# Linear attention on fp32 matmuls without operand splits, in a macaron transformer block

## The chip, the cores and the metric

One core of a Trainium2 chip runs the whole block. The metric is the device time of one execution in microseconds. The kernel before has a median of 711.12 us over 3 runs (710.69 to 712.21).

## What is computed

A macaron block on x of 16 x 256 tokens (4096 rows) with 128 features, all in fp32:

```
x = x + 0.5 * ffn(layernorm(x))
x = x + attention(layernorm(x))
x = x + 0.5 * ffn(layernorm(x))
```

The FFN is a mixture of 16 experts (width 64, four chosen per token in two of four groups) and a shared expert. The attention is linear, with 16 heads of 8 features, 64 random features per head, within each batch of 256 tokens:

```
q, k, v = x @ w_qkv.T                       # per head: 256 x 8
q' = exp(q @ rf.T / 8 - |q|);  k' likewise  # per head: 256 x 64
kv  = k'.T @ v                              # 64 x 8
den = q' @ sum_n k'                         # 256
out = (q' @ kv) / (den + 1e-6)
y   = out @ w_out.T + b_out
```

## The kernel before

The kernel is written engine by engine: each of the five engines has its own list of instructions, in the order in which it runs them, and semaphores (names such as `exp_done`, `kv_ready`) are the only ties between them. No planner orders the work; what stands behind a waiting instruction on its engine waits too.

There are three stages: FFN 1 over 8 chunks of 512 tokens, attention over 16 rows of 256 tokens (one batch each), FFN 2 over 8 chunks. The order inside attention is given by one function `row(a)` on each engine; rows 0 and 1 are written out, a hardware loop runs the middle, the last ones are written out. A row works on several batches at once: on TensorE, row `a` makes features and kv of batch `a`, o of batch `a-1`, the projection of batch `a-2`, the stacks of batch `a+1` and the q/k/v product of batch `a+2`.

To reach near-fp32 accuracy on the faster fp32r matmuls, an operand is split into a rounded high part and a low part (value minus high part), and two or three passes are added. One batch goes through these steps:
- `qkv_product` (L1423): tokens stationary, 384 columns of w_qkv, a true fp32 matmul, into the PSUM banks T0 and T1. ScalarE copies them to `qkv` (`qkv_copy`, L634).
- `stack_hi` (ScalarE), `stack_lo` (VectorE, L1075), `squares_and_dup` (GpSimd, L469 and L475), `norms` (ScalarE, L652 and L654) and `norm_parts` (VectorE, L1100 and L1102) build `stack`: per group of four heads 104 columns, namely high, low and high part again of q or k, and the norms. `transpose_stack` (L1436) turns it; `stack_copy` on ScalarE (T0, L659) and VectorE (T1, L1106) brings it to `qk_r`.
- `k_unit` (L1460) and `q_unit` (L1469): fp32r matmuls that give the exponents, 512 columns a unit, four units each; ScalarE takes Exp into `exp_k` (L667) and `exp_q` (L680).
- k' is split: high part on ScalarE (`k_hi_part`), low part on VectorE (`k_lo_part`, L1112). v is split on VectorE (`v_parts`, L1084 and L1085). `kv_product` (L1483) has v (high and low side by side, with a column of ones) stationary and k' moving, 16 fp32r passes of 256 columns.
- `kv_copy` (ScalarE), `transpose_kv` (L1499), `kv_sums` (L1140, L1146) and `kv_parts` (L1156 to L1162, VectorE) fold the result, mask it and split it.
- q' is split on GpSimd (`q_split`, L487 and L490). `o_product` has kv stationary (128 columns) and q' moving: 24 fp32r passes of 256 columns (L1261 to L1263).
- `o_copy`, `transpose_o` (L1522), `divide` (VectorE, L1119 to L1124), `transpose_on` (L1529), `on_copy`, `projection` (L1535), `add_projection` (VectorE, L1130), `bias` (GpSimd).

The layer norm of a later batch (`att_stats`, `ln_apply`) stands between these on VectorE. Where FFN 2 begins, VectorE also does the routing of its first chunk, and the first combine matmul (L1362) waits for it.

Of the kernel before, what the change touches and what calls it, by code (L numbers as in the profile page):

```python
# [50 lines left out]
SLOT = 16  # L51
BT = 2 * P
ROWS = TOKENS // BT
DIAG = P + 2 * SLOT
# [13 lines left out]
K_CREDIT = 4  # L68
QF_CREDIT = 4
KV_CREDIT = 1  # L70
KV_COPY_CREDIT = 1
KV_TR_CREDIT = 2
O_CREDIT = 2
O_COPY_CREDIT = 1
# [7 lines left out]
V_STEPS = 2  # L82
KV_STEPS = 4
# [3 lines left out]
ALL_CONSTS = ROUTE_CONSTS + 7  # L87
# [3 lines left out]
def macaron_kernel(nc, x, wall, gate_k, gate_b, wqkv, wout, b_out, rft, pair_sel, norm_sel, out):  # L91
# [3 lines left out]
    with ExitStack() as ctx:  # L95
# [70 lines left out]
        qkv = sb("qkv", [P, 2, 3 * H])  # L166
# [7 lines left out]
        v_r = sb("v_r", [P, 2, QG, P], F32R)  # L174
        exp_k = sb("exp_k", [P, 2 * 1024])
        exp_q = silu_g[:].rearrange("p b n -> p (b n)")

        k_lo = x_hi[:, 0:2048]
        q_lo = x_hi[:, 2048:4096]
        k_hi = x_lo[:, 0:2048]  # L180
        q_hi = x_lo[:, 2048:4096]
        kv_t = sb("kv_t", [P, 4 * BT])
        kv_tmp = sb("kv_tmp", [P, 2, 4, 2 * SLOT])
        kv_sum = sb("kv_sum", [P, 2, 4, 2 * SLOT])
        kv_own = sb("kv_own", [P, 2, 4, 2 * SLOT])
        head_mask = sb("head_mask", [P, 2 * SLOT])
        kv_hi = sb("kv_hi", [P, 2, 4 * DIAG], F32R)
        kv_lo = sb("kv_lo", [P, 2, 4 * DIAG], F32R)
        o_sb = sb("o_sb", [P, CT])
        den = sb("den", [P, 2 * HEADS])  # L190
# [16 lines left out]
        qk = qkv[:, :, 0:2 * H].rearrange("p t (g d) -> p t g d", g=2 * QG)  # L207
# [18 lines left out]
        v_step = sem("v_step")  # L226
        kv_step = sem("kv_step")
# [35 lines left out]
        qkv_copied = sem("qkv_copied")  # L263
        squares_ready = sem("squares_ready")
        n2_ready = sem("n2_ready")
        ln_ready = sem("ln_ready")
        norm_split = sem("norm_split")
        norm_ready = sem("norm_ready")
        stack_ready = sem("stack_ready")
# [7 lines left out]
        k_hi_done = sem("k_hi_done")  # L277
        k_lo_done = sem("k_lo_done")
        q_hi_done = sem("q_hi_done")
        q_lo_done = sem("q_lo_done")  # L280
        kv_ready = sem("kv_ready")
        kv_copied = sem("kv_copied")
        kv_tr_ready = sem("kv_tr_ready")
        kv_tr_read = sem("kv_tr_read")
        kv_split = sem("kv_split")
# [19 lines left out]
        sel_raw = kv_t  # L305
# [13 lines left out]
        def attention(eng, row, loop_end=ROWS - 2):  # L319

            row(0)
            row(1)
            with eng.Fori(2, loop_end) as a:
                row(a)
            for a in range(loop_end, ROWS - 2):
                row(a)
# [54 lines left out]
        def _(pool):  # L384
# [115 lines left out]
            def row(a):  # L500
                if has(a, 1):
                    squares_and_dup(a + 1)
# [1185 lines left out]
```

## Time and profile before

| | |
|---|---|
| median of 3 runs | 711.12 us (710.69 to 712.21) |
| profiled execution, its span | 710.5 us, 13025 instructions |
| TensorE matmul busy | 609.3 us (86%), 3264 instructions |
| TensorE weight load busy | 487.2 us (69%) |
| VectorE busy | 597.9 us (84%), 1572 instructions |
| ScalarE busy | 431.1 us (61%), 756 instructions |
| GpSimd busy | 404.9 us (57%), 426 instructions |
| mean granted TensorE clock | 0.992 |

The span runs from the first to the last instruction on the core; the whole time is some 0.6 us longer. Busy time is a union over an engine's instructions. Matmuls are pipelined: the time from the start of one to the start of the next is shorter than the duration of one, so the first counts for what TensorE can do. A matmul of true fp32 operands shows as two weight loads and two matmul records, one of fp32r operands or a transpose as one. Tile names in the rows are those of the program; `x_hi<-exp_k,x_lo` is the low part of k' and `x_hi<-silu_g,x_lo` that of q', because these parts live in buffers of the FFN, as q' itself does (`silu_g`). PSUM tile pY is also called T2 in the code.

### The profile page before, as it was taken

How to read it: one execution, taken by the hardware profiler on the slowest of the kernel's cores; microseconds unless marked ns; L12 is line 12 of the kernel's file. 1: busy time of each engine (PE TensorE's matmuls, PEld its weight loads, DVE VectorE, ACT ScalarE, POOL GpSimd, SP SyncE). 2: the span in 40 equal slices, each digit the busy share in tenths (PEclk: the TensorE clock that was granted, in tenths of full speed). 3: DMA queues.
4: the chain of work that ended last, by engine and by line, in shares of the span. 5: the costliest groups of instructions: out<-in, count | busy, mean ns of one | idle time of the engine just before them, and what ended most of it. 6: DMA issues, size and time to landing. Idle time of an engine off the chain costs nothing.

```text
span 710.5 us, 13025 instructions
## 1 busy us (share of the span) xinstructions
PE 609.3 (86%) x3264; PEld 487.2 (69%) x3264; DVE 597.9 (84%) x1572; ACT 431.1 (61%) x756; POOL 404.9 (57%) x426
## 2 busy tenths in 40 slices
PE   2689999999989778788888888877889999999997
PEld 1467777877867567676777677676667777777875
DVE  3898889889886689888999988988799889889873
ACT  4355664665655567677776676675455664665653
POOL 3455446545546566777677677776145545545554
PEclk9999999999999899999999999999999999999999
DMA  5200000000000000000000000000000000000000
GB/s 189 80 1 1 1 0 0 0 0 0 0 1 0 1 1 1 0 0 0 0 0 0 0 0 0 0 1 0 1 0 1 15 15 15 0 15 15 1 16 30
DMA packets 5882, 7.17 MB, mean 10 GB/s; under 512 B 856, under 2 KB 5344, under 8 KB 5856
## 3 DMA queue, kind: packets, MB, share of 16 engines
q1 hardware_dynamic: 5424, 5.10, 2.3%
q10 hardware_dynamic: 432, 1.77, 0.7%
q8 instruction: 11, 0.18, 0.1%
q14 instruction: 15, 0.12, 0.1%
HBM read 4.77 MB, written 2.10 MB: 10 GB/s over the span
## 4 chain that ended last, share of the span: by engine, by line
PE 38%; DVE 37%; issue 12%; POOL 7%; ACT 2%; DVEq 2%; DMA 1%; POOLq 0%; ACTq 0%
DVE x_hi L1112 5%; POOL gated_lo L437 5%; DVE xn L795 5%; DVE stack L1075 4%; PE pC L1362 3%; PE pG L1261 3%; PE pG L1263 2%; PE pG L1262 2%; PE pU L1263 2%; PE pU L1261 2%; PE pU L1262 2%; PE pY L1261 2%; PE pY L1263 2%; PE pY L1262 2%; DVE stats L782 2%
## 5 line engine op out<-in xcount | busy, mean ns | idle before, releaser
L437 POOL TENSOR_TENSOR gated_lo<-gated,gated_hi 128x512 fp32r<-128x512 f32 x144 | 185.1, 1290 | 194.8 <-ACT gated_hi L538 193.7
L600 ACT ACTIVATE silu_g<-pG 128x512 f32<-128x512 f32 x128 | 76.3, 596 | 88.2 <-PE pG L1263 85.1
L538 ACT ACTIVATE gated_hi<-gated 128x512 fp32r<-128x512 f32 x144 | 90.7, 630 | 58.7 <-DVE gated L1000 54.9
L964 DVE TENSOR_TENSOR weighted<-pC,silu_g 128x512 f32<-128x512 f32 x128 | 87.3, 682 | 34.4 <-PE pC L1362 16.1
L490 POOL TENSOR_TENSOR x_hi<-silu_g,x_lo 128x512 fp32r<-128x512 f32 x64 | 87.6, 1369 | 5.3
L1000 DVE TENSOR_TENSOR gated<-pU,weighted 128x512 f32<-128x512 f32 x128 | 87.4, 682 | 1.2
L1362 PE MATMUL pC<-combine_t,sel_r 128*128 (+1 forms) x128 | 52.8, 412 | 14.1 <-DVE weighted L964 12.7
L487 POOL TENSOR_SCALAR x_lo<-silu_g 128x512 fp32r<-128x512 f32 x64 | 44.7, 699 | 33.3 <-PE pC L1263 27.3
L1261 PE MATMUL pY<-gated_hi,w_hi 128*128 128x512 f32 x144 | 57.3, 398 | 1.6 <-POOL gated_lo L437 1.5
L1263 PE MATMUL pY<-gated_hi,w_lo 128*128 128x512 f32 x144 | 56.7, 394 | 0.0
L1262 PE MATMUL pY<-gated_lo,w_hi 128*128 128x512 f32 x144 | 56.6, 393 | 0.0
L1261 PE MATMUL pG<-x_hi,w_hi 128*128 (+1 forms) x128 | 54.9, 429 | 0.0
L795 DVE TENSOR_SCALAR xn<-X,meanvar,rstd 128x128 f32 (+1 forms) x96 | 51.4, 592 | 2.5 <-POOL rstd L395 2.5
L1261 PE MATMUL pU<-x_hi,w_hi 128*128 (+1 forms) x128 | 52.5, 410 | 0.3 <-DVE gated L1000 0.2
L1263 PE MATMUL pG<-x_hi,w_lo 128*128 (+1 forms) x128 | 51.4, 401 | 0.0
L1263 PE MATMUL pU<-x_hi,w_lo 128*128 (+1 forms) x128 | 51.1, 400 | 0.0
L1262 PE MATMUL pU<-x_lo,w_hi 128*128 (+1 forms) x128 | 51.0, 398 | 0.0
L1262 PE MATMUL pG<-x_lo,w_hi 128*128 (+1 forms) x128 | 50.9, 397 | 0.0
L1112 DVE TENSOR_TENSOR x_hi<-exp_k,x_lo 128x512 fp32r<-128x512 f32 x64 | 47.6, 785 | 3.6 <-ACT x_lo L538 3.6
L1436 PE MATMUL T<-ident,stack 128*104 128x128 f32 x256 | 35.1, 280 | 13.6 <-DVE stack L1102 12.4
L680 ACT ACTIVATE silu_g<-pG 128x512 f32<-128x512 f32 x64 | 36.9, 613 | 13.1 <-PE pG L1469 11.9
L1362 PEld LDWEIGHTS pC<-combine_t,sel_r 128*128 128x128 f32 x128 | 24.2, 189 | 27.5 <-DVE weighted L964 19.4
(190 smaller groups left out, 1668.2 us busy)
## 6 DMA issues: line engine op xcount, KB each, us to landing
X<-x_dram SPq DMA_DIRECT2D x8, 256.0 KB, 2.7
out_dram<-X SPq DMA_DIRECT2D x8, 256.0 KB, 2.1
exp_k<-wall_dram ACTq DMA_DIRECT2D x1, 576.0 KB, 4.9
silu_g<-wall_dram ACTq DMA_DIRECT2D x1, 576.0 KB, 6.1
gated<-wall_dram ACTq DMA_DIRECT2D x1, 576.0 KB, 9.2
kv_t<-pair_sel_dram SPq DMA_DIRECT2D x1, 512.0 KB, 8.9
wqkv_sb<-wqkv_dram SPq DMA_DIRECT2D x1, 192.0 KB, 2.7
rf_raw<-rft_dram SPq DMA_DIRECT2D x12, 2.0 KB
```

The costliest lines, as they stand in the source:

```text
L437: nc.gpsimd.tensor_tensor(gated_lo[:, j % 3], gated[:, j % 3], gated_hi[:, j % 3].bitcast(F32), ALU.subtract).then_inc(gated_lo_done, 1)
L490: nc.gpsimd.tensor_tensor(q_lo[:, cols], exp_q[:, cols], q_hi[:, cols].bitcast(F32), ALU.subtract).then_inc(q_lo_done, 1)
L538: return nc.scalar.activation(o, i, ACT.Copy)
L600: nc.scalar.activation(silu_g[:, j % 4], pG[:, j % 2], ACT.Silu).then_inc(silu_done, 1)
L795: last = nc.vector.tensor_scalar(xn[:, t * H:(t + 1) * H], X[:, ds(x0 + t * H, H)], meanvar[:, t, 0:1], rstd[:, t:t + 1], ALU.subtract, AL ...
L964: tt(weighted[:, j % 2], pC[:], silu_g[:, j % 4], ALU.mult).then_inc(s_used, 1)
L1000: tt(gated[:, j % 3], up, factor, ALU.mult).then_inc(gated_done, 1)
L1112: tt(k_lo[:, cols], exp_k[:, cols], k_hi[:, cols].bitcast(F32), ALU.subtract).then_inc(k_lo_done, 1)
L1261: nc.tensor.matmul(o, w_h, x_h, start=start, stop=False)
L1262: nc.tensor.matmul(o, w_h, x_l, start=False, stop=False)
L1263: return nc.tensor.matmul(o, w_l, x_h, start=False, stop=stop)
L1362: nc.tensor.matmul(pC[:], sel_r[:, j * P:(j + 1) * P], combine_t[:, cols], start=True, stop=True).then_inc(c_ready, 1)
```

## The change

The attention's two products with k' and q' become true fp32 matmuls on unsplit operands.
- In `kv_product` k' is stationary (128 columns: two heads) and v moving: 18 columns, two heads of 8 and a column of ones each (`v_ones`, two buffers in turn). 16 fp32 matmuls of 18 columns. The result needs no transpose and no folding; `kv_mask` (VectorE) keeps the two heads' own blocks.
- In `o_product` kv is stationary with 32 columns a head pair, at four column positions of the array, and q' moving: 8 fp32 matmuls of 256 columns, and the result goes to bank 1 of pU.
- Gone: the splits of k', v, kv and q', the transposes and sums of kv, the copies of kv and of qkv. GpSimd keeps the duplicate of the high part, the layer norm's power and the bias.
- The q/k high part and the squares (function Square) are taken from PSUM by ScalarE (`qk_hi`), the q/k low part and v from PSUM by VectorE (`qk_lo`); both stand early in a row.
- The o transposes, the divide and the projection of a batch move up one row: they belong to batch `a-1` and stand between the features and kv halves of batch `a`, in bank pC. The k units now go by halves of the heads, not of the tokens, so half of kv can start after two Exps.
- The last batch's projection is done before the FFN 2 chunks; the wait for it moves to the first combine matmul.
- The loop body holds two rows.

```diff
-            def kv_product(a, half):
+            def kv_product(a, half, p):
                 if half == 0:
-                    pe.wait_ge(v_ready, a + 1)
-                    pe.wait_ge(k_lo_done, 4 * a + (4 + K_CREDIT))
-                    pe.wait_ge(kv_copied, a + KV_COPY_CREDIT)
-                for g in (2 * half, 2 * half + 1):
-                    o = pU[:, g // 2, (g % 2) * BT:(g % 2 + 1) * BT]
-                    for n, (t, k) in enumerate([(0, k_hi), (0, k_lo), (1, k_hi), (1, k_lo)]):
-                        col = t * HEADS * NF + g * BT
-                        last = nc.tensor.matmul(o, v_r[:, t, g, :], k[:, col:col + BT], start=(n == 0), stop=(n == 3))
...
+                    pe.wait_ge(v_ready, 2 * a + 2)
+                    if not isinstance(a, int) or a > 0:
+                        pe.wait_ge(kv_masked, a)
+                pe.wait_ge(exp_done, 8 * a + (2 * half + 2 + EXP_CREDIT))
+                for b in range(4):
+                    pair = 4 * half + b
+                    for t in range(2):
+                        col = (2 * half + t) * CT + b * P
+                        last = nc.tensor.matmul(pU[:, 0, pair * KVW:(pair + 1) * KVW], exp_k[:, col:col + P],
+                                                v_ones[:, p, t, 2 * pair:2 * pair + 2, :].rearrange("p h s -> p (h s)"),
+                                                start=(t == 0), stop=(t == 1))
+                last.then_inc(kv_ready, 1)
...
+            def o_product(a):
+                pe.wait_ge(kv_masked, a + 1)
+                pe.wait_ge(exp_done, 8 * a + (8 + EXP_CREDIT))
+                if not isinstance(a, int) or a > 0:
+                    pe.wait_ge(o_copied, a)
+                for half in range(2):
+                    for j in range(4):
+                        pair = 4 * half + j
+                        last = nc.tensor.matmul(pU[j * COLS:(j + 1) * COLS, 1, half * BT:(half + 1) * BT],
+                                                kv_own[:, pair, :], exp_q[:, pair * BT:(pair + 1) * BT],
+                                                start=True, stop=True, tile_position=(0, j * COLS))
                 last.then_inc(o_ready, 1)
```

The new small steps on ScalarE and VectorE:

```diff
+            def qk_hi(a, t):
+                bank = qkv_bank(t)
+                act.wait_ge(qkv_ready, 2 * a + (t + 1))
                 act.wait_ge(stack_t_ready, 4 * a + STACK_CREDIT)
-                copy(qk_stack[:, :, :, 0:32], qk).then_inc(stack_ready, 1)
+                copy(qk_stack[:, t, :, 0:32],
+                     bank[:, 0:2 * H].rearrange("p (g d) -> p g d", g=2 * QG)).then_inc(stack_hi_ready, 1)
+
+                act.wait_ge(n2_ready, a + N2_CREDIT)
+                nc.scalar.activation(squares[:, t], bank[:, 0:2 * H], ACT.Square).then_inc(squares_ready, 1)
...
+            def qk_lo(a, t, p):
+                bank = qkv_bank(t)
+                dve.wait_ge(squares_ready, 2 * a + (t + 1))
+                tt(qk_stack[:, t, :, 32:64], bank[:, 0:2 * H].rearrange("p (g d) -> p g d", g=2 * QG),
+                   qk_stack[:, t, :, 0:32].bitcast(F32), ALU.subtract).then_inc(stack_lo_ready, 1)
+
+                dve.wait_ge(kv_ready, 2 * a + (2 - 4 + KV_CREDIT))
+                nc.vector.tensor_copy(v_ones[:, p, t, :, 0:HD],
+                                      bank[:, 2 * H:3 * H].rearrange("p (h d) -> p h d", d=HD)).then_inc(v_ready, 1)
```

The row after the change, in the order of each engine (the conditions for the first and last rows left out):

```
TensorE:  k0 k1 | o_product(a-1) | k2 | transpose_o(a-1) | k3 | kv_product(a,0) | q0 q1 |
          transpose_on(a-1) | kv_product(a,1) | transpose_k_stack(a+1) | q2 | transpose_x(a+2) |
          q3 | projection(a-1) | transpose_q_stack(a+1) | qkv_product(a+2)
ScalarE:  Exp k0 | qk_hi(a+1,0) | Exp k1 | qk_hi(a+1,1) | o_copy(a-1) | Exp k2 k3 q0 q1 |
          on_copy(a-1) | norms(a+1) | Exp q2 | stack_copy(a+1,2) | Exp q3 | x_t_copy(a+2) |
          stack_copy(a+1,0)
VectorE:  qk_lo(a+1,0) qk_lo(a+1,1) | divide(a-1) | squared_norms(a+1) | ln_apply(a+2) |
          norm_parts(a+1) | kv_mask(a) | add_projection(a-1) | att_stats(a+3) |
          stack_copy(a+1,3) stack_copy(a+1,1)
GpSimd:   stack_dup(a+1) | rstd(a+2) | bias(a-1)
```

## Rows read from the trace of the kernel before

**Rows 1.** Busy us by engine in a steady row; then clock, DMA share, GB/s.
```profile
332.00:348.00 16.00, 13.40 (x97) 11.41 (x96) 14.31 (x36) 11.38 (x24) 11.69 (x15) 1.00 0.00 0
```

**Rows 2.** Groups of VectorE by line, 236 to 485 us: count, busy us, mean ns, idle before.
```profile
L1112 DVE TENSOR_TENSOR x_hi<-exp_k,x_lo 128x512 fp32r<-128x512 f32 x64 | 47.6, 785 | 3.6 <-ACT x_lo L538 3.6
L1085 DVE TENSOR_TENSOR v_r<-qkv,v_r 128x128 fp32r<-128x128 f32 x30 | 27.4, 913 | 1.0
L1106 DVE CAST qk_r<-T 104x512 fp32r<-104x512 f32 x30 | 20.2, 675 | 0.9 <-PE T L1436 0.9
L1130 DVE TENSOR_TENSOR X<-pY,X 128x256 f32 x11 | 4.6, 418 | 0.0
...
L1075 DVE TENSOR_TENSOR stack<-qkv,stack x16: 718/1776/1783, 224.0 to 470.6; 128x512 fp32r<-128x512 f32 x16
```

**Rows 3.** Group of GpSimd, 236 to 485 us.
```profile
L490 POOL TENSOR_TENSOR x_hi<-silu_g,x_lo 128x512 fp32r<-128x512 f32 x61 | 83.7, 1372 | 5.1
```

**Rows 4.** TensorE in order of time, one steady row: start us, us.
```profile
333.48 0.91 PE L1429 MATMUL T<-wqkv_sb,x_t 128*128 128x384 f32 x2 [1.20 <-DVE qk_r L1106]
334.15 0.73 PE L1460 MATMUL pG<-rf_r,qk_r 104*128 104x256 f32 x4
...
338.64 0.28 PE L1261 MATMUL pC<-x_lo,kv_hi 128*128 128x256 f32 x1
338.75 0.28 PE L1262 MATMUL pC<-x_hi,kv_hi 128*128 128x256 f32 x1
...
339.69 0.61 PE L1535 MATMUL pY<-wout_sb,on_t 128*128 128x128 f32 x4
...
343.68 1.05 PE L1436 MATMUL T<-ident,stack 128*104 128x128 f32 x8 [0.78 <-DVE stack L1102]
```

**Rows 5.** Weight loads of the 128-column fp32 matmul, attention rows.
```profile
L1535 PEld LDWEIGHTS pY<-wout_sb,on_t 128*128 128x128 f32 x52 | 6.9, 190 | 0.0
```

**Rows 6.** Groups of ScalarE by line, 236 to 485 us.
```profile
L680 ACT ACTIVATE silu_g<-pG 128x512 f32<-128x512 f32 x62 | 35.7, 614 | 10.9 <-PE pG L1469 9.8
L652 ACT ACTIVATE ln_n<-n,norm_least 128x64 f32<-128x64 f32 x15 | 5.9, 393 | 0.0
L538 ACT ACTIVATE on_t<-pY 128x256 f32<-128x256 f32 x14 | 5.7, 407 | 0.0
L654 ACT ACTIVATE norm<-ln_n 128x64 f32<-128x64 f32 x15 | 3.9, 258 | 0.5
```

**Rows 7.** VectorE in order of time: statistics, aggregation and what follows.
```profile
345.03 0.49 DVE L782 BATCH_NORM_STATS2 stats<-X 128x6 f32 x2 [0.16 <-DVE xn L795]
345.84 0.67 DVE L1106 CAST qk_r<-T 104x512 fp32r<-104x512 f32 x1
```

**Rows 8.** TensorE in order of time: rows 0, 1, 14, 15; first combine matmul.
```profile
236.54 0.86 PE L1460 MATMUL pG<-rf_r,qk_r 104*128 104x256 f32 x4
252.87 0.94 PE L1460 MATMUL pG<-rf_r,qk_r 104*128 104x256 f32 x4
...
462.85 0.93 PE L1460 MATMUL pG<-rf_r,qk_r 104*128 104x256 f32 x4
476.19 0.72 PE L1460 MATMUL pG<-rf_r,qk_r 104*128 104x256 f32 x4
...
507.32 0.58 PE L1362 MATMUL pC<-combine_t,sel_r 128*128 128x512 f32 x1 [0.69 <-ACT combine_t L538]
```

**Rows 9.** VectorE in order of time: first and last instruction of the routing.
```profile
497.99 0.21 DVE L818 TENSOR_TENSOR sfc<-pG,gb_rows 128x64 f32<-128x64 f32 x1
...
505.69 0.22 DVE L942 TENSOR_TENSOR combine_s<-combine,combine_s 128x64 fp32r<-128x64 f32 x1
```

**Rows 10.** Row 0: busy us by engine and clock; TensorE in order of time.
```profile
244.00:245.00 1.00, 1.00 (x7) 1.00 (x6) 1.00 (x2) 0.00 (x0) 1.00 (x2) 0.50 0.00 0
...
244.05 0.41 PE L1483 MATMUL pU<-x_lo,v_r 128*128 128x256 f32 x1
244.26 0.41 PE L1483 MATMUL pU<-x_hi,v_r 128*128 128x256 f32 x1
```

More of the change, by code:

```diff
@@ L317, in before_attention, with attention, qkv_bank @@
             return f0 == 0 and isinstance(c, int) and c == CHUNKS - 1
[L319 to L327, printed above, removed]
+        def attention(eng, row, loop_end=ROWS - 4):
+            row(0, 0)
+            row(1, 1)
+            with eng.Fori(2, loop_end, 2) as a:
+                row(a, 0)
+                row(a + 1, 1)
             for a in range(loop_end, ROWS - 2):
-                row(a)
+                row(a, a % 2)
+        def qkv_bank(t):
+            return (T0, T1)[t]
         class Steps:
@@ L1178, in row @@
+            def row(a, p):
+                if has(a, 1):
+                    qk_lo(a + 1, 0, 1 - p)
+                    qk_lo(a + 1, 1, 1 - p)
+                if has(a, -1):
+                    divide(a - 1)
                 if has(a, 1):
                     squared_norms(a + 1)
-                if has(a, 0):
-                    k_lo_part(a, 2)
-                    k_lo_part(a, 3)
                 if last(a):
@@ L1357, in chunk @@
                                 pe.wait_ge(combine_t_ready, f + 1)
+                                if not prev and f0 > 0:
+                                    pe.wait_ge(att_x_added, ROWS)
                                 if prev:
@@ L1366, in chunk @@
                         if j == 3:
-                            if not prev and f0 > 0:
-                                pe.wait_ge(att_x_added, ROWS)
                             pe.wait_ge(y_done, f + Y_CREDIT)
@@ L1487, in transpose_kv @@
-            def transpose_kv(a, now):
-                pe.wait_ge(kv_copied, a + (1 + KV_COPY_CREDIT))
-                for jh, bank in enumerate((T0, T1)):
-                    if has(now, 1):
-                        pe.wait_ge(qkv_copied, 2 * now + (3 + jh))
-                    elif has(now, 0):
-                        pe.wait_ge((qk_even_ready, qk_odd_ready)[jh], 2 * now + 2)
-                    else:
-                        pe.wait_ge(kv_tr_read, 2 * now - 2)
-                    for k in range(4):
-                        j = 4 * jh + k
-                        last = nc.tensor.transpose(bank[:, k * P:(k + 1) * P], kv_t[:, j * P:(j + 1) * P], ident[:])
-                    last.then_inc(kv_tr_ready, 1)
@@ L1515, in o_product @@
                 last.then_inc(o_ready, 1)
             def transpose_o(a):
-                pe.wait_ge(o_copied, a + (1 + O_COPY_CREDIT))
+                pe.wait_ge(o_copied, a + 1)
+                if not isinstance(a, int) or a > 0:
+                    pe.wait_ge(att_x_added, a)
                 for t in range(2):
-                    for jh in range(2):
-                        c = (2 * t + jh) * P
-                        last = nc.tensor.transpose(T2[:, c:c + P], o_sb[:, jh * BT + t * P:jh * BT + (t + 1) * P],
+                    for half in range(2):
+                        c = (2 * t + half) * P
+                        last = nc.tensor.transpose(pC[:, c:c + P], o_sb[:, half * BT + t * P:half * BT + (t + 1) * P],
```

389 lines of the change are left out of this document (114 added, 275 removed).

## The prediction

> **What bounds the kernel now.** I read the clock and the busy time by stretch first, then the groups of instructions by line for the attention rows, then the order of time on TensorE and VectorE inside one row. Rows 1 to 13 take 16.15 us each (from 252.87 to 462.85) [rows 8]; in 16.0 us of the steady stretch VectorE works 14.3, TensorE 13.4 by modelled ends, ScalarE 11.4 and GpSimd 11.7, and the granted clock is 1.0 [rows 1]. VectorE is the bound. In its rows the reader should see two things. It spends its time on operand splits: four k' splits of 785 ns, two v splits, one q/k split [rows 2]. And several last longer than their shape asks for: the same 128x512 q/k split has 718 ns where GpSimd is idle and 1776 ns on average, while GpSimd runs q' subtractions of 1372 ns [rows 2, 3]. So removing the splits on both engines removes their own time and the waiting of one for the other.
>
> TensorE has slack only by appearance. Its matmuls are issued one behind the other at a pitch that is shorter than the duration of one: 0.117 us for a 256-column fp32r pass, 0.114 for a 128-column transpose (1.05 us for eight is seven pitches and one end of 0.27), and, since each true fp32 matmul is two records, 0.113 per record at 128 columns (four in 0.61) [rows 4]. The 384-column fp32 product takes two records and 0.67 us until the next matmul starts, 0.335 per record [rows 4]. Counted in pitches, a row before is: stack transposes 16 x 0.114 = 1.8, q/k/v product 1.34, features 16 x 0.117 = 1.9, kv 16 x 0.117 = 1.9, kv transposes 0.9, o 24 x 0.117 = 2.8, the rest 1.1; sum 11.8 of 16.15.
>
> **The change, part by part.**
>
> *Removed.* VectorE loses 4 x 0.785 + 2 x 0.91 (v split) and the 1.78 split [rows 2], the kv folding and the kv split (some 3 us together): it keeps about 7.5 us a row (my estimates by their columns: two q/k low parts and two v copies from PSUM, 1.3; the divide, 1.1; norms 0.7; layer norm 1.8; norm columns 0.4; mask 0.35; residual add 0.42; two stack copies 1.35). ScalarE loses four k' roundings, the copies of qkv and of kv; it gains two squares and keeps about 9.5. GpSimd keeps under 3. None of the three can bound a row of 14 us or more by sum; they bound only by order.
>
> *kv product.* 16 fp32 matmuls with 128 stationary and 18 moving columns, so 32 records. No such record is in the trace. With streaming alone, 18/128 of 0.113, the 32 cost 0.5 us; with a weight load of its full 190 ns unhidden [rows 5] they cost 6.1. The nearest row is the 128-column fp32 record, whose weight load is the same: 0.113 [rows 4, 5]. I take it: 3.6 us in two halves of 1.81, against 1.9 before: +1.7.
>
> *o product.* 8 fp32 matmuls of 256 moving columns, 16 records. Between 0.113 at 128 and 0.335 at 384 columns a record of 256 is 0.224 [rows 4]. One after the other that is 3.6 us; if four column groups ran fully beside each other, 0.9. The two records of one matmul use the same 32 columns and the order in the trace is strict, so I let only neighbours overlap: 9 x 0.224 = 2.0, and allow 0.1 (my choice) at each change of shape: 2.2 us, against 2.8 before. Both ends stay in the range. The serial row is the nearer in kind; I still take the middle, because each row in the trace fills all columns, where nothing could run beside it.
>
> The Trainium skill (TensorE: Matmul & The Clock Gate, Part 3) states that tiles in different column groups run together, 2.38 times as fast with three; no run here shows it, and an estimate by it is 3.6 / 2.38 = 1.5 us. The Trainium skill (TensorEngine Tiling, Key Properties) says against the change that switching the tiling mode drains the engine; two switches a row at one pipeline end each (0.28 - 0.117, [rows 4]) would be some 0.3 us, an estimate, or 5 us over all rows.
>
> *kv transposes* go: -0.9. So TensorE's own row becomes 12.2 us with these values, no less than before: the gain cannot come from TensorE's work, only from its waits.
>
> **One new row, in TensorE's order.** From the first k feature matmul to that of the next row. Pitches from [rows 4], ScalarE and VectorE times from [rows 6, 7, 2]; 0.05 us from one engine's end to the next one's start:
> - k0, k1: 0.46. o product of the row before: 2.20. k2: 0.23.
> - The o transposes wait for the copy of o (a 512-column ScalarE operation, 0.60), which starts when o ends: idle 0.55. Transposes 0.46, k3 0.23.
> - kv, first half: 1.81. q0, q1: 0.46. The divide on VectorE (1.1) lies beside the kv half. on transposes 0.23. kv, second half: 1.81.
> - The next row's k stack waits for the norm columns: q1's Exp, the on copy (0.41), Ln 0.39, Exp 0.26 on ScalarE, then 0.45 on VectorE. Idle 0.46. Transposes 0.92.
> - q2, x transposes, q3, projection: 1.14.
> - The q stack's even bank waits for ScalarE's copy of the k stack, which is queued behind the Exp of q2 (0.6 + 0.6): idle 0.44. Transposes 0.46.
> - Its odd bank waits for VectorE's copy of the k stack, and VectorE is in order: residual add (only after the projection) 0.42, layer norm statistics 0.81, copy 0.68: idle 1.06. This is the wait that is late next. Transposes 0.46.
> - q/k/v product: 0.67, idle 0.26 for the second stack copy (0.68), 0.67.
>
> Sum: 12.2 of work and 2.8 idle = 15.0 us, against 16.15 [rows 8]. If o were quicker than 1.9, ScalarE would still be at its squares (2.6 us into the row), so the row would not fall under 14.7.
>
> **The whole.** Milestones before are the first k matmul of rows 0, 1, 14 and 15 and the first combine matmul of FFN 2 [rows 8].
> - Start of row 0: the odd stack copy no longer stands behind the v split: 236.54 becomes 235.6.
> - Row 0 has no o, divide or projection; it is held by Exp waits: 11.8 for 16.33.
> - Rows 1 to 13: 13 x 15.0 = 195.0 for 210.0.
> - Row 14 (no q/k/v product, no x transposes): 12.5 for 13.34.
> - Row 15 and hand-over: last Exp at 9.7, x transposes, o to 12.4, copy and transposes to 13.8, divide, low part, logits to 16.5, on copy, table load and Sigmoid to 19.0, scores to tokens 19.7. The routing took 7.9 from its first to its last instruction with a divide of 1.0 inside [rows 9]; now 7.4. With the combine transposes and copy, 28.5 for 31.1.
>
> 235.6 + 11.8 + 195.0 + 12.5 + 28.5 = 483.4 for 507.3: -23.9. Both FFN parts are the same instructions; the wait for the residual, moved to the first combine matmul of FFN 2, lies under the routing. Profiled span 710.5 - 23.9 = 686.6, and the 0.6 around it: **687 us**, against 711.1 (the profiled execution's 710.5 and the median agree to 0.1%).
>
> **Rivals.**
> 1. *The o matmuls run one behind the other* (the slower side). For it: every pair in the trace does. Against it: none of those had columns left free. Price 1.6 us in each of 16 rows, on the path since nothing of the new row can go in front: 687 + 26 = 713 us. The point from which it decides: an o product of 3.7 us (2.2 + 24/16) ends at no gain.
> 2. *The clock falls.* In row 0 before it stood at 0.5 (1.2 GHz) after some us of thin feature matmuls, and the fp32r pitch was 0.21 instead of 0.117 [rows 10]. In the new row the kv halves hold only 18 moving columns per record and four short waits follow. If the second half of each row ran so, 4.3 us of work would be 3.8 longer, of which the idle absorbs 1.3: +2.5 x 15, 725 us. Against it: full clock at all steady rows so far [rows 1].
> 3. *The weight loads aren't hidden* by 18 columns: 32 x (0.190 - 0.113) = 2.5 a row [rows 5], in 15 rows 37: 725 us.
> 4. *Better than forecast*: kv records much shorter than 0.113, at 0.06 a row of 13.3: about 660; or the o tiles fully side by side: 682.
> 5. *The change does not do what it says*: Square needs a table of its own, as Sigmoid does at the hand-over. Then at least two loads a row appear on ScalarE and nothing is gained. Little speaks for it.
>
> **How the numbers follow.** Forecast 50% (its own range 678 to 699, from waits 0.8 us a row either way); serial o 17%; clock 12%; loads 8%; better 9%; the rest 4%. The 80% range is 671 to 717. A difference under 0.2% (1.4 us) can't be told from none: faster is the forecast, the better case and a part of the milder forms of 1 to 3: 0.71; within 0.2%: 0.06; slower: 0.23.
>
> **What would show it.** Right: a row period near 15.0; kv records 0.11 apart; two o matmuls overlapping in time and the o product near 2.2; no VectorE operation over its shape's time; TensorE idle longest before the q stack's odd bank, released by VectorE's stack copy; a clock of 1.0. Wrong: 3.6 us of o, kv records 0.19 apart, a clock of 0.5 inside rows, table loads in attention, or ScalarE ending last in a row.

## The result, and the profile after

The change made the kernel slower: 731.72 us (median; 728.87 to 735.8), against 711.66 us (710.69 to 713.14) for the kernel before. The ratio is 1.0283, 95% interval 1.0247 to 1.032. The forecast was 687 us with a range of 671 to 717. The profiled execution has a span of 729.9 us.

The page of the kernel after: busy us, share of the span and instructions of each engine, and the granted clock of TensorE in 40 slices, in tenths.

```profile
PE 627.0 (86%) x3264; PEld 501.4 (69%) x3264; DVE 468.7 (64%) x1348; ACT 377.4 (52%) x692; POOL 249.8 (34%) x264
...
PEclk9999999999999797978978777777799999999999
```

VectorE has lost 129 us of work (597.9 before), ScalarE 54 (431.1) and GpSimd 155 (404.9). TensorE has gained 18 (609.3), and its clock is low in the middle, where attention is; before it was full there [rows 1]. The windows view shows this by stretch: for each the busy us of PE, PEld, DVE, ACT and POOL with their instructions, the granted clock, then DMA share and GB/s. The first stretch holds rows 0 to 13 of attention and most of row 14, the others follow the row that starts at 357.01.

```profile
240.00:490.00 250.00, 211.54 (x1383) 179.33 (x1383) 92.45 (x304) 117.49 (x278) 33.05 (x58) 0.82 0.00 0
...
357.00:361.00 4.00, 2.89 (x29) 1.84 (x28) 1.24 (x4) 3.17 (x8) 0.98 (x3) 1.00 0.00 0
361.00:364.80 3.80, 3.80 (x26) 3.80 (x25) 2.14 (x7) 1.16 (x3) 0.57 (x1) 0.68 0.00 0
364.80:368.10 3.30, 3.30 (x18) 3.30 (x17) 0.42 (x2) 1.29 (x5) 0.00 (x0) 0.50 0.00 0
368.10:373.00 4.90, 4.79 (x23) 4.48 (x23) 0.97 (x4) 1.92 (x5) 0.05 (x1) 0.54 0.00 0
373.00:376.20 3.20, 1.86 (x8) 0.98 (x9) 1.68 (x5) 0.52 (x1) 0.67 (x1) 1.00 0.00 0
```

In the same 250 us the kernel before had a clock of 0.99:

```profile
240.00:490.00 250.00, 206.48 (x1461) 175.45 (x1461) 221.21 (x534) 174.87 (x350) 177.78 (x209) 0.99 0.00 0
```

A clock of 0.50 is 1.2 GHz, 1.00 is 2.4. It falls inside the first half of the kv product (361 to 364.8 us), stays at 1.2 GHz through the second half and the transposes behind it, and is back in the stretch with the waits. In the stretch in which it fell TensorE was busy for 3.80 us of 3.80; the stretch ahead of it has one wait, 1.11 us (2.89 busy of 4.00).

TensorE of the kernel after in order of time (start us, us, operation, count, and in brackets the idle time before it with what ended it). First the last eighth of FFN 1, then the row at full clock that runs from 342.02 to 357.01, then parts of the row at the low clock (357.01 to 376.20). L1332 and L1341 are the features, L1370 the o product, L1382 the o transposes, L1356 the kv product, L1307 the stack transposes.

```profile
219.29 0.66 PE L1176 MATMUL T<-ident,y_sb 128*128 128x128 f32 x4 [1.90 <-DVE v_ones L999]
...
224.26 0.44 PE L1144 MATMUL T<-ident,xn 128*128 128x128 f32 x2 [1.99 <-DVE v_ones L999]
...
342.76 1.07 PE L1370 MATMUL pU<-silu_g,kv_own 128*32 128x256 f32 x16
343.76 0.50 PE L1332 MATMUL pG<-rf_r,qk_r 104*128 104x256 f32 x2
345.45 0.66 PE L1382 MATMUL pC<-ident,o_sb 128*128 128x128 f32 x4 [1.19 <-ACT o_sb L481]
...
346.18 1.86 PE L1356 MATMUL pU<-v_ones,exp_k 128*128 128x18 f32 x16
347.88 0.72 PE L1341 MATMUL pG<-qk_r,rf_r 104*128 104x256 f32 x4
...
348.66 1.86 PE L1356 MATMUL pU<-v_ones,exp_k 128*128 128x18 f32 x16
...
353.39 0.65 PE L1307 MATMUL T<-ident,stack 128*104 128x128 f32 x4 [0.27 <-ACT qk_r L481]
355.13 0.65 PE L1307 MATMUL T<-ident,stack 128*104 128x128 f32 x4 [1.10 <-DVE qk_r L1020]
...
364.85 3.44 PE L1356 MATMUL pU<-v_ones,exp_k 128*128 128x18 f32 x16
368.12 1.93 PE L1307 MATMUL T<-ident,stack 128*104 128x128 f32 x8
```

Five things are to be seen. The kv product's 16 records take 1.70 us from their start to the next matmul at full clock, 0.106 each, and 3.27 at half clock. The o product's 16 records take 1.00 us, not the 2.2 forecast. The o copy is waited for longer than forecast (1.19 against 0.55), the VectorE stack copy about as forecast (1.10 against 1.06). Two waits of 1.90 and 1.99 us for VectorE's copy of v stand in FFN 1, where the prediction saw nothing.

The starts of the rows (first k feature matmul; before: [rows 8]) put the loss in place:

```
us                          before    after   forecast
start of row 0              236.54   240.17   235.6
row 0                        16.33    16.35    11.8
rows 1 to 13, each           16.15    17.26    15.0
row 14                       13.34    14.96    12.5
row 15, to first combine     31.1     30.5     28.5
first combine matmul        507.32   526.37   483.4
```

The single rows of after are of two kinds: 14.91, 15.17, 14.99 and 15.00 us, and 16.4 to 19.3 us, 18.3 on average, for the other nine of rows 1 to 13. So the question for the experiments is what makes the clock fall in these nine, and whether 15.0 us holds without it. Behind the hand-over both kernels are the same: 203.2 and 203.5 us to the end of the span.

### The profile page after: what moved, and what is told of

Read it like the earlier page. It is cut to its first block, busy times and chain, and to the rows that moved or that the text cites. A ratio compares the mean times of both kernels' runs of the same rounds, so it can differ in the third digit from the quotient of the medians.

```text
span 729.9 us, 11839 instructions
## 1 busy us (share of the span) xinstructions
PE 627.0 (86%) x3264; PEld 501.4 (69%) x3264; DVE 468.7 (64%) x1348; ACT 377.4 (52%) x692; POOL 249.8 (34%) x264
## 4 chain that ended last, share of the span: by engine, by line
PE 41%; DVE 12%; issue 6%; ACT 6%; POOL 3%; DVEq 1%; ACTq 0%; POOLq 0%
PE pU L1356 9%; PE T L1307 5%; PE pG L1341 3%; DVE qk_r L1020 2%; PE T L1300 2%; POOL gated_lo L410 2%; PE pC L1235 2%; ACT squares L583 2%; DVE stats L699 2%; PE pC L1395 1%; PE pC L1382 1%; PE pG L1138 1%; PE pG L1136 1%; PE pG L1137 1%; PE pY L1136 1%
## 5 line engine op out<-in xcount | busy, mean ns | idle before, releaser
L1356 PEld LDWEIGHTS pU<-v_ones,exp_k 128*128 128x128 f32 x512 | 78.2, 241 | 0.0
L1356 PE MATMUL pU<-v_ones,exp_k 128*128 128x18 f32 x512 | 77.4, 298 | 0.0
L603 ACT ACTIVATE exp_k<-pG 128x512 f32<-128x512 f32 x64 | 39.3, 619 | 57.1 <-PE pG L1332 57.1
L1307 PE MATMUL T<-ident,stack 128*104 128x128 f32 x256 | 49.6, 344 | 21.0 <-DVE qk_r L1020 16.8
L1235 PE MATMUL pC<-combine_t,sel_r 128*128 (+1 forms) x128 | 53.0, 414 | 14.3 <-DVE weighted L881 12.9
L448 POOL TENSOR_TENSOR X<-X,bout_rows 128x256 f32 (+1 forms) x16 | 11.6, 724 | 153.3 <-DVE X L1043 153.3
L1307 PEld LDWEIGHTS T<-ident,stack 128*104 128x104 f32 x256 | 38.3, 170 | 28.1 <-DVE qk_r L1020 21.6
```

The source lines that it names most:

```text
L603: nc.scalar.activation(exp_k[:, cols], pG[:, u % 2], ACT.Exp, scale=NF ** -0.5).then_inc(exp_done, 1)
L1235: nc.tensor.matmul(pC[:], sel_r[:, j * P:(j + 1) * P], combine_t[:, cols], start=True, stop=True).then_inc(c_ready, 1)
L1307: last = nc.tensor.transpose(bank[0:STACK, i * BT + t * P:i * BT + (t + 1) * P], stack[:, 2 * QG * t + 2 * s + i, :].bitcast(F32), ident[:])
L1356: last = nc.tensor.matmul(pU[:, 0, pair * KVW:(pair + 1) * KVW], exp_k[:, col:col + P], v_ones[:, p, t, 2 * pair:2 * pair + 2, :].rearrang ...
```

## The experiments

**What sets the clock.** The first theory was that the clock falls for the kv product itself, 16 records on end in which only 18 columns move. To move more columns without a change to anything else, the same 18 columns are read several times over by one matmul; the extra results land in parts of the bank that are written again or not read.

```diff
-  nc.tensor.matmul(pU[:, 0, pair * KVW:(pair + 1) * KVW], exp_k[:, col:col + P],
-                   v_ones[:, p, t, 2 * pair:2 * pair + 2, :].rearrange("p h s -> p (h s)"), ...
+  v2 = v_ones[:, p, t, 2 * pair:2 * pair + 2, :].rearrange("p h s -> p (h s)")
+  nc.tensor.matmul(pU[:, 0, pair * KVW:(pair + REP) * KVW], exp_k[:, col:col + P],
+                   v2.unsqueeze(1).broadcast_to((P, REP, KVW)), ...       # REP = 7, or 3
```

With REP = 7, 126 columns:

> The changed kernel, and in the kv product each fp32 matmul moves its own 18 columns seven times over (126 columns), with the same weight loads; the extra results are overwritten by the next head pair. A 128-column fp32 record had a pitch of 0.11 us, the same as the 18-column record now shows, so the streaming costs TensorE nothing at full clock. Clock theory (the changed kernel loses because the granted clock falls to 0.5 in most rows, and it falls because the kv product streams so little): the clock in 240 to 490 us goes from 0.82 to near 1.0, rows take 15.0 instead of 17.3 us, and the time falls by 13 x 2.3 = 30 and some 6 more for rows 0 and 14 and the hand-over: 696 us (690 to 705), faster than the kernel before. Order theory (the loss is in the waits and in the k'-stationary form itself; the clock is a consequence of the waits): the clock stays near 0.82 and the time is 731 or more.

With REP = 3, 54 columns:

> As the 126-column kernel, with 54 moving columns (each pair's 18 three times). Clock theory: somewhere between 732 and the 126-column time, with a mean clock between; if the lack of streaming decides, fewer rows are slow, 700 to 725. Order theory: 732, clock 0.92.

Measured: 694.98 us with 126 columns (ratio 0.9741 to the kernel before, 0.9723 to 0.9759), and 717.11 us with 54 (1.0063, 1.004 to 1.0087). The kernel with seven times the columns is 37 us quicker than the changed one. The windows view of the 126-column kernel, the same 250 us and then two stretches of FFN 1 (its rows come sooner, so the 250 us hold more of them):

```profile
240.00:490.00 250.00, 199.15 (x1549) 159.52 (x1546) 108.81 (x369) 131.39 (x303) 36.46 (x63) 0.98 0.00 1
...
221.00:225.00 4.00, 3.27 (x10) 2.21 (x8) 1.30 (x2) 1.11 (x2) 1.28 (x1) 0.73 0.00 0
225.00:229.00 4.00, 2.74 (x8) 2.22 (x9) 1.21 (x4) 1.36 (x3) 0.00 (x0) 0.70 0.00 0
```

And of the 54-column kernel, with its kv product in order of time below it:

```profile
240.00:490.00 250.00, 207.82 (x1484) 172.88 (x1481) 99.37 (x325) 124.31 (x292) 33.75 (x59) 0.90 0.00 1
```

```profile
343.31 1.89 PE L1358 MATMUL pU<-v_ones,exp_k 128*128 128x54 f32 x16
```

The clock of attention goes 0.82, 0.90, 0.98 with 18, 54 and 126 columns, while 16 records take 1.86, 1.89 and 1.95 us at full clock: the columns are nearly free in time, and they are what differs. Rows 1 to 13 take 15.08 us each on average with 126 columns, none over 15.42. With 54, rows of 15.0 and of 19 us alternate from row 3 to row 11. In this loop, then, the number of moving columns in the kv product decides on the clock; the runs don't say by what rule.

**Whether busy work elsewhere in the row would do as well.** The o product, back to 128 stationary columns (zeros outside the head's own 32) and summed in turn, keeps the array filled for longer, with the kv product at its 18 columns. The mask writes each pair's columns 160 apart, so that a window of 128 of kv_pad holds one pair beside zeros:

```diff
-  nc.tensor.matmul(pU[j * COLS:(j + 1) * COLS, 1, half * BT:(half + 1) * BT], kv_own[:, pair, :],
-                   exp_q[:, pair * BT:(pair + 1) * BT], start=True, stop=True, tile_position=(0, j * COLS))
+  nc.tensor.matmul(pU[:, 1, half * BT:(half + 1) * BT], kv_pad[:, half, j * P:(j + 1) * P],
+                   exp_q[:, pair * BT:(pair + 1) * BT], start=(j == 0), stop=(j == 3))
```

> The changed kernel with the o product undone in one respect: kv stationary is padded with zeros to all 128 columns and the four pairs of a half are summed in turn, so no two matmuls can run beside each other. Both theories: the o product takes 16 x 0.224 = 3.6 us instead of 1.1. Order theory: each row is 2.5 us longer less the part of the 1.1 us wait for the o copy that does not shrink: 732 + 30 = 760. Clock theory: the added 2.5 us stream densely, so the clock can fall less often; then the row is 15.0 + 2.5 = 17.5 at full clock, and the time stays within 725 to 745 although TensorE does 2.5 us more a row.

Measured: 762.7 us (1.0713, 1.0686 to 1.0741), 31 us over the changed kernel. The same 250 us:

```profile
240.00:490.00 250.00, 223.01 (x1252) 196.21 (x1251) 84.68 (x272) 107.71 (x252) 28.81 (x51) 0.82 0.00 0
```

The clock is 0.82, as without it. Fuller work at another place of the row does not bring it back. The time is the one that the order theory named (760 us), and the clock theory's 725 to 745 was missed: it had hoped that dense work anywhere in the row would lift the clock. The order theory falls all the same by the 126-column run, which has the same orders and the full clock; what falls here is only the hope of the clock theory. This run mixes a low clock with the price of the product, so the price was measured again at full clock, below.

**The narrow passes in the kernel before.** Here each of its kv matmuls moves 18 columns instead of 256; most of k'v is left out.

```diff
-  nc.tensor.matmul(o, v_r[:, t, g, :], k[:, col:col + BT], start=(n == 0), stop=(n == 3))
+  nc.tensor.matmul(o[:, 0:18], v_r[:, t, g, :], k[:, col:col + 18], start=(n == 0), stop=(n == 3))
```

> The kernel before with its 16 kv passes cut from 256 moving columns to 18, same count and same weight loads; it leaves out most of k'v. Clock theory: it does less and its granted clock falls below 0.99 in the attention rows; VectorE bounds those rows, so part of it is hidden: 711 to 730, with low clock to be seen in 250 to 480 us. Order theory: TensorE has no less slack than before, the clock stays at 0.99 and the time at 708 to 712.

Measured: 717.91 us (1.0054, 1.0023 to 1.0085). The same 250 us and two of its passes:

```profile
240.00:490.00 250.00, 208.89 (x1417) 178.72 (x1416) 218.75 (x522) 171.60 (x345) 173.63 (x205) 0.93 0.00 0
```

```profile
344.10 0.26 PE L1483 MATMUL pU<-x_lo,v_r 128*128 128x18 f32 x1
344.21 0.26 PE L1483 MATMUL pU<-x_hi,v_r 128*128 128x18 f32 x1
```

The kernel does less and is some 4 us slower by the ratio. A pass of 18 columns starts 0.11 us after the one before it, one of 256 columns 0.117 [rows 4], so nothing was gained by the smaller passes; the clock went from 0.99 to 0.93, and row 0 took 17.6 us and three of rows 1 to 13 took 17.9 to 18.0, the others 16.0 to 16.3. It looks like the same effect, weaker, in a kernel with none of the 32-column tiles and with fp32r passes in place of fp32.

**Narrow work, or idle time?** A rival stayed: that the clock fell for the waits of about 3 us a row. The kernel of this run has the 18 columns again, and three changed orders (shown below) that take most of the waits away.

> The changed kernel with its own 18 columns in the kv product, and all three orders of the 665 us kernel (v waited for later, the stack copy first on VectorE, the o copy first on ScalarE). This asks whether the clock fell for the idle time that TensorE spent in its waits, or for the narrow product itself. Theory of the narrow product: the waits are gone and the clock still falls in the rows; at the changed kernel's loss per row of 2.3 us over its full clock row the time is 665 + 16 x 2.3 = 702 us, range 690 to 715, and the granted clock of the row loop stays under 0.9. Rival, the idle time: the clock is back at 0.97 or more and the time is 663 to 672 us.

Measured: 717.93 us (1.0096, 1.0064 to 1.0127). Windows view, then a steady row's one long wait and the second half of its kv product:

```profile
240.00:480.00 240.00, 230.34 (x1381) 201.98 (x1381) 91.98 (x302) 114.04 (x271) 32.52 (x57) 0.72 0.00 0
```

```profile
351.94 0.66 PE L1383 MATMUL pC<-ident,o_sb 128*128 128x128 f32 x4 [0.54 <-ACT o_sb L482]
...
355.91 3.44 PE L1357 MATMUL pU<-v_ones,exp_k 128*128 128x18 f32 x16
```

With fewer waits the clock is lower still, 0.72 against 0.82: TensorE is busy 230 of 240 us by its records. Its waits of over 0.1 us, averaged over rows 2 to 13, come to 0.58 us a row here, 2.72 in the changed kernel, 2.64 in the kernel before and 2.97 in the 126-column kernel, which has the full clock. So the theory of idle time falls for these rows. The expectation of the other one (702, at most 715 us) was 3 us too low at its upper end, since it took the loss per row as fixed; the rows average 16.7 us, 3.4 over the same kernel with 126 columns. The Trainium skill (TensorE: Matmul & The Clock Gate, HAM oscillation — how this bites in real kernels) describes the fall of the clock as one that idle time of TensorE between bursts brings on. The trace differs for this loop: the clock is lowest where TensorE waits least (0.58 us a row), and the measurement decides. Elsewhere the trace agrees in part: a low clock stands behind the two waits for v in FFN 1 with 126 columns, though not in the changed kernel (next run), and a low clock stands in rows of the last run below, where TensorE waits 4.13 us a row and moves 256 columns in each kv pass.

**The entry.** This kernel and the next two are the 126-column kernel with one more order changed each. In the last eighth of FFN 1 TensorE's instructions ask for v one step of the loop (j) later; the transposes beside them, and the steps on VectorE and ScalarE that take their results, move along (the cut is shortened to TensorE's part).

```diff
-  if j == 4: pe.wait_ge(v_ready, 1)
-  if j == 5: pe.wait_ge(v_ready, 2); transpose_x(LN_ATT + 1, T1, 2)
+  if j == 5: pe.wait_ge(v_ready, 1)
+  if j == 6: pe.wait_ge(v_ready, 2); transpose_x(LN_ATT + 1, T1, 2)
```

> As the wide kv product with 126 columns (695 us), and in the last eighth of FFN 1 TensorE asks for VectorE's copy of v one step later, as does the residual transpose beside it. Entry theory: the row loop of the changed kernel starts late because TensorE waits 1.90 and 2.00 us there for v, and a low clock follows; with the two waits gone, row 0 starts at 236.5 to 240 instead of 243.7 and the time is 688 to 692 us. Rival: another wait takes their place and the time stays at 694 to 696 us.

Measured: 688.68 us (0.9674, 0.9655 to 0.9693), 6.3 less than with the waits. Row 0, and the waits for the o copy and for VectorE's stack copy in a steady row:

```profile
236.43 0.93 PE L1331 MATMUL pG<-rf_r,qk_r 104*128 104x256 f32 x4
...
312.28 0.65 PE L1382 MATMUL pC<-ident,o_sb 128*128 128x128 f32 x4 [1.11 <-ACT o_sb L482]
...
321.96 0.65 PE L1306 MATMUL T<-ident,stack 128*104 128x128 f32 x4 [1.10 <-DVE qk_r L1021]
```

Row 0 starts at 236.43 us, against 240.17 in the changed kernel and 243.72 in the 126-column kernel, whose clock fell to 0.73 and 0.70 between and behind its two waits (its window rows above) while the changed kernel's profile has 1.00 over FFN 1. So the waits cost 3.7 us, and the fall another 3.5 where it comes. Why it comes with 126 columns and not in the changed kernel, with the same waits, the runs don't show.

**The order on VectorE.** VectorE's order in the row of the changed kernel, where the wait of 1.10 us comes from, in order of time:

```profile
353.26 0.42 DVE L1043 TENSOR_TENSOR X<-pC,X 128x256 f32 x1 [2.23 <-PE pC L1395]
353.61 0.48 DVE L699 BATCH_NORM_STATS2 stats<-X 128x6 f32 x2
354.24 0.25 DVE L704 BATCH_NORM_AGGREGATE meanvar<-stats 128x2 f32<-128x6 f32 x2 [0.16 <-DVE stats L699]
354.40 0.67 DVE L1020 CAST qk_r<-T 104x512 fp32r<-104x512 f32 x1
```

The edit puts the stack copy of group 3 ahead of the residual addition, and that of group 1 ahead of the statistics:

```diff
+  if has(a, 1): stack_copy(a + 1, 3)
   if has(a, -1): add_projection(a - 1)
+  if has(a, 1): stack_copy(a + 1, 1)
   if has(a, 3): att_stats(a + 3)
...
-  if has(a, 1): stack_copy(a + 1, 3); stack_copy(a + 1, 1)
```

> As the run before it in this list, and VectorE does the next row's stack copy of group 3 ahead of the residual addition, that of group 1 next, and the statistics last. Order theory: TensorE's wait of 1.1 us for that copy goes from each of the 15 rows, and rows fall from 15.0 to 14.0 us: 13 to 15 us less than the run before it, about 677 us. Rival (another engine takes over, the output copy on ScalarE above all, since TensorE comes to it sooner): rows stay over 14.6 us, 685 us or more.

Measured: 675.11 us (0.9472, 0.9445 to 0.9499), 13.6 less; rows 1 to 13 take 13.88 us instead of 15.08. In the row the eight transposes now stand in one piece:

```profile
307.85 0.66 PE L1383 MATMUL pC<-ident,o_sb 128*128 128x128 f32 x4 [1.10 <-ACT o_sb L482]
...
315.79 1.08 PE L1307 MATMUL T<-ident,stack 128*104 128x128 f32 x8 [0.27 <-ACT qk_r L482]
317.12 1.56 PE L1300 MATMUL T<-wqkv_sb,x_t 128*128 128x384 f32 x4 [0.25 <-ACT qk_r L482]
```

The wait of 1.10 is gone (the first combine matmul comes at 469.54 us for 484.68), 0.25 for ScalarE's copy has come. The o copy is still waited for by 1.10 us.

**The order on ScalarE.** There the o copy is queued behind a copy and a square of the next row, which are ready but not urgent; in the changed kernel:

```profile
344.21 0.41 ACT L481 ACTIVATE stack<-T 128x256 fp32r<-128x256 f32 x1
344.48 0.43 ACT L583 ACTIVATE squares<-T 128x256 f32<-128x256 f32 x1
344.74 0.65 ACT L481 ACTIVATE o_sb<-pU 128x512 f32<-128x512 f32 x1
```

```diff
   if has(a, 0): k_features(a, 1)
-  if has(a, 1): qk_hi(a + 1, 1)
   if has(a, -1): o_copy(a - 1)
+  if has(a, 1): qk_hi(a + 1, 1)
```

> As the run before it in this list, and ScalarE copies the o product's result out ahead of the next row's last copy of q k. Theory that ScalarE's order holds the o copy: TensorE's wait for it falls from 1.1 to about 0.55 us, rows 0.5 us shorter, 7 to 8 us less than the run before it. Rival: what was put behind it (the last copy of q k) is now waited for by as much, and the time is within 2 us of the run before it.

Measured: 665.34 us (664.39 to 665.97; 0.9335, 0.9318 to 0.9351), 9.8 less. Rows take 13.33 us, 0.55 less each:

```profile
303.79 0.65 PE L1383 MATMUL pC<-ident,o_sb 128*128 128x128 f32 x4 [0.55 <-ACT o_sb L482]
...
304.52 1.95 PE L1357 MATMUL pU<-v_ones,exp_k 128*128 128x126 f32 x16
306.23 0.72 PE L1341 MATMUL pG<-qk_r,rf_r 104*128 104x256 f32 x4
...
309.26 1.05 PE L1307 MATMUL T<-ident,stack 128*104 128x128 f32 x8 [0.31 <-DVE stack L1017]
```

What was put behind it costs nothing: the wait for the norm columns stays at 0.31. The gain is more than the 7 to 8 us expected. The 0.55 that is left is the copy's own length, as the prediction's ledger had it. Rows 1 to 14 make up 7.7 of the 9.8 us; another 1.3 is an earlier start of row 0 (235.3 for 236.6), whose cause was not followed up. This kernel leaves no work out (the extra columns are read and not used) and is quicker than both kernels of the case.

**What the four column groups are worth.** The 126-column kernel (695 us) with the full o product, both at full clock:

> As the wide kv product with 126 columns (695 us), but the o product has 128 stationary columns, zeros outside the head's own 32, and is summed in turn. At full clock this measures what four groups of 32 columns are worth. Theory that the four run side by side: 16 records take 3.3 us instead of 1.0, some of it eaten by the wait for the copy that ends it only if ScalarE was late (1.1 against 0.55 us), rows 16.6 to 17.3 us, the time 720 to 731 us. Rival (the earlier run with full columns was slow by its clock alone): rows stay under 15.5 us, 703 us or less.

Measured: 723.02 us (1.0142, 1.012 to 1.0164). In order of time:

```profile
323.12 3.62 PE L1373 MATMUL pU<-silu_g,kv_pad 128*128 128x256 f32 x16
326.38 0.59 PE L1334 MATMUL pG<-rf_r,qk_r 104*128 104x256 f32 x2
327.42 0.66 PE L1385 MATMUL pC<-ident,o_sb 128*128 128x128 f32 x4 [0.45 <-ACT o_sb L483]
```

16 records take 3.26 us to the next matmul where four groups of 32 columns took 1.00: 2.26 more. The wait for the o copy falls from 1.11 to 0.45, which gives back 0.66; rows should grow by some 1.6 and grow by 1.61 (16.69 against 15.08). The rival, a row under 15.5 us, falls. In the whole kernel the groups are worth 28 us.

**The same move in the kernel before.** There TensorE waits 1.2 us a row for a stack copy, and the copy of group 3 stands behind the statistics:

```diff
+  if has(a, 1): stack_copy(a + 1, 3)
   if has(a, -2): add_projection(a - 2)
   if has(a, 2): ln_apply(a + (2 + LN_ATT), (a + 2) * BT, 2)
...
-  if has(a, 1): stack_copy(a + 1, 3)
```

> The kernel before with one order of its VectorE changed: the next row's stack copy of group 3 ahead of the residual addition and the statistics. It is the same wait (1.2 us a row in the kernel before, its copy behind the statistics) and tells how much of 665 us any kernel of this shape could have had. If the order alone gives it: rows 16.15 to about 15.1 us, 16 to 17 us less, about 696 us. Rival (TensorE then waits for the copy after it, that of group 1, or for the exponentials, whose waits of 0.8 and 0.5 us a row the trace has): 703 us or more.

Measured: 749.5 us (1.0524, 1.0505 to 1.0542): 38 us slower than before. The first side, 696 us, falls; the second had named 703 us or more, with no upper end. VectorE in one of its rows, in order of time:

```profile
343.60 0.69 DVE L1106 CAST qk_r<-T 104x512 fp32r<-104x512 f32 x1 [1.24 <-PE T L1436]
...
346.61 1.13 DVE L1084 CAST v_r<-qkv 128x128 fp32r<-128x128 f32 x1 [0.43 <-PE pU L1483]
```

And TensorE beside it:

```profile
345.19 0.44 PE L1269 MATMUL pY<-ident,xn 128*128 128x128 f32 x2 [1.39 <-DVE xn L795]
...
350.44 1.01 PE L1429 MATMUL T<-wqkv_sb,x_t 128*128 128x384 f32 x2 [1.84 <-DVE qk_r L1106]
```

The expectation took it that the wait of 1.2 us is for the copy that was moved. In the kernel before it is not. The moved copy, that of group 3, runs at 345.84 us [rows 7], and TensorE has no wait behind it. The wait ends with the copy of group 1, which stands behind the v splits (VectorE, then TensorE):

```profile
348.81 0.68 DVE L1106 CAST qk_r<-T 104x512 fp32r<-104x512 f32 x1
...
349.55 0.91 PE L1429 MATMUL T<-wqkv_sb,x_t 128*128 128x384 f32 x2 [1.19 <-DVE qk_r L1106]
```

So this run moved a copy that nobody waited for, and VectorE now comes to it 1.24 us before TensorE has made what it is to copy, and stands idle for another 0.43 further on. It has no idle time to give: it worked 14.3 of 16.0 us [rows 1]. What stands behind the copy comes later: TensorE waits 1.39 for the layer norm and 1.84 for group 1's copy, 0.65 more than before. The two make up 2.04 us, and the row grows by 2.0, to 18.15 us at full clock. Rows above 18.2 (up to 21.5) come on top, with a clock of 0.83 in the one from 351.16 to 370.64 us. Here the clock falls with full-width kv passes and more waiting, 4.13 us a row. How much a right order could have given the kernel before stays open. What the run does show is the price of a copy that stands too early on an engine without slack. In the 675 us kernel VectorE also waits for TensorE at its moved copy, by some 1.0 us, and that costs nothing, since VectorE is busy there for less than half of the row.

## Why the prediction was wrong, point by point

**The clock: the step that failed.** The forecast priced the whole row at full clock. In the changed kernel the clock is 0.82 over attention, and that is the larger part of the miss. The prediction had this as rival 2, with its place (the second half of each row, behind the kv product) and its price (2.5 us a row, 725 us), and gave it 12%. The price was right as an average: rows 1 to 13 of the changed kernel take 17.26 us and those of the 126-column kernel 15.08, 2.18 more. It does not fall on every row: four of them lose nothing and nine lose 3.2 us on average. And rival 2 named two things, the 18 columns and the waits behind them; the runs bear out the first. What failed is the sentence "Against it: full clock at all steady rows so far". The windows [rows 1] show a full clock for rows in which every kv pass moves 256 columns. They say nothing about 32 records of 18, and the narrow passes in the kernel before (717.9 us) show what that evidence was worth. The evidence for rival 2 was misread as well. The stretch at 0.50 in row 0 [rows 10] is the kv product with 256 columns in each pass, and the features ahead of it move 256 columns too. The fall, at 241.3 us, comes within the last of three waits of TensorE, 0.60, 0.59 and 1.53 us:

```profile
242.02 0.80 PE L1469 MATMUL pG<-qk_r,rf_r 104*128 104x256 f32 x2 [1.53 <-ACT silu_g L680]
```

So no row of before tells of narrow work, for or against. That rival 2 came true for its narrow records, though its evidence was of another kind, is luck.

**The entry: a step left out.** "Both FFN parts are the same instructions" was wrong. The changed kernel has TensorE wait for VectorE's v copies at steps 4 and 5 of FFN 1's last loop, 1.90 and 1.99 us. Row 0 was forecast at 235.6, was 240.17, and is at 236.43 with these waits one step later.

**The sum.** 731.7 is 44.7 us over 687. Giving TensorE 126 columns to move takes off 36.7; moving the waits takes off 6.3. What is left is 688.7, 1.7 over the forecast. So two causes make up the miss, one given too small a chance and one not seen. The split depends on the order: in the profiles the entry costs the changed kernel 3.7 us and all that follows it some 39, since the low clock at the entry came only with the 126 columns. Of the last 1.7 us, 1.2 are the term "the 0.6 around it": the time is 1.8 us over the span both for the changed kernel (731.7 and 729.9) and for this one (688.6 and 686.8). The span itself was forecast at 686.6. That it comes within 0.2 us is partly luck, as its terms missed by up to 1.1 us either way: row 0 starts 0.8 late, row 0 is 0.4 and rows 1 to 13 are 1.1 longer, the hand-over is 1.0 shorter, and the part behind it 1.1 shorter.

**The row of 15.0 us** came out in total, but by luck, as two of its terms missed by over a microsecond in opposite directions. Work was forecast at 12.2 and is 12.2; idle at 2.8 and is 2.8 (1.11, 0.31, 0.27 and 1.10 in the kernel of 688.7 us). Inside the work, the o product was 1.2 us too dear (1.00 for 2.2): I let only neighbours overlap, and all four groups run side by side. The kv product was close: 1.70 for 1.81 in its first half, and 1.94 in its second, where the end of the last record shows before the wait. Against that the features were 1.1 us too cheap: I counted pairs by their pitch of 0.117, 1.84 us in all, and they take 2.9: a pair between other work takes 0.33, one that stands before a wait 0.50, and four on end 0.56 and 0.86. Why a pair costs more than its pitch was not tested. Inside the idle time, the o copy cost 1.11 for 0.55, just as the sentence "ScalarE would still be at its squares" says it should once o is quick; the norm columns 0.31 for 0.46, ScalarE's copy 0.27 for 0.44, and the last 0.26 of idle was none in this row. The pitch of a transpose was read as 0.114; [rows 4] give (1.05 - 0.27) / 7 = 0.111, which changes nothing.

**The four groups.** The prediction cited the Trainium skill (TensorE: Matmul & The Clock Gate, Part 3) for 2.38 times with three column tiles. Here four tiles give 3.26 / 1.00 = 3.3 times, so the trace agrees that they run together. A record of 256 columns over the full width takes 3.26 / 16 = 0.204 us there, where the prediction took 0.224 between two rows. Four groups at that pitch would take 0.8 us, so of the 1.00 at most 0.2 is left for a stop at the two changes of tile mode; the prediction's estimate was 0.3, with 0.2 in its sum.

**The serial o product** (rival 1, 17%) and **unhidden weight loads** (rival 3, 8%) fell: o takes 1.00 us, and a kv record 0.106 with a weight load of its own. **Square and its table** (rival 5) fell: no table load stands between the Exp and the squares of the changed kernel. **Milestones:** row 0 took 12.2 us at full clock for 11.8 forecast, row 14 12.4 for 12.5, row 15 with the hand-over 27.6 for 28.5 (688.7 us kernel).

**The signs read in advance.** Of those the text listed, four came true: a stack copy that is waited for by 1.1 us before the odd bank (though the o copy is waited for as long), kv records 0.11 apart, o matmuls that overlap, and no VectorE operation over its shape's time. A row near 15.0 us came in four rows of thirteen. "A clock of 0.5 inside rows" was on the list for a wrong forecast, and is what the profile shows.

## What to carry to other kernels

When a change turns full-width matmuls into many narrow ones with a weight load each, price the row a second time at half the clock, unless the trace of before has such a stretch at full clock; a busy TensorE is no protection. If the moving operand is narrow, try reading its columns several times over: 16 records took 1.95 us for 1.86 here, and it was worth 37 us in this loop. An engine freed from work is worth more once the order on it is changed too: look at what stands in its queue ahead of the copy that the bound engine waits for. Make sure in order of time that it is this very copy that ends the wait, and that the engine has idle time to spend.

## What the runs showed of the hardware

- The granted clock of attention went 0.82, 0.90, 0.98 with 18, 54 and 126 moving columns in 32 records a row, and 0.72 with 18 columns and fewer waits. A low clock also stands in rows with 256 columns in each pass and 4.13 us of waits a row (the 749.5 us kernel). By what rule the chip decides stays open.
- A matmul record costs 0.106 us at full clock with 18 moving columns and a 128-column weight load, in fp32, and 0.11 in fp32r; with 126 columns 0.107 (1.71 us for 16 in the kernel of 665 us, 304.52 to 306.23).
- Fp32 matmuls with 32 stationary columns in four column groups run beside each other, both records of each: 16 records of 256 columns in 1.00 us, 3.26 when they fill all columns.
- The two waits of 1.9 and 2.0 us on TensorE in FFN 1 can cost twice: 3.7 us of waits, and about 3.5 more in the 126-column kernel, where the clock fell behind them, none in the changed kernel's profile, where it did not.
